# Turning the normalised x by transposing DMAs instead of by TensorE, from the fourth batch on

**Profiler page.** The page is one execution under the profiler, slowest core; times in us unless marked ns, Lnnn a source line. Parts: engine busy times, 40 slices in busy tenths (PEclk is TensorE's granted clock), DMA queues, the critical chain, the costliest instruction groups (busy, mean ns, idle before and its releaser), DMA issues.

```text
span 1459.9 us, 26532 instructions
## 1 busy us (share of the span) xinstructions
PE 1361.1 (93%) x10084; PEld 779.4 (53%) x10084; DVE 1181.3 (81%) x1921; ACT 966.2 (66%) x2027; POOL 361.9 (25%) x454
## 2 busy tenths in 40 slices
PE   5899999999999999989999999999999319999999
PEld 5667777777766677654444444444444104444444
DVE  7978899999999988866888887888899998655441
ACT  7988989898989888764422224999889883222200
POOL 1555555555555555510111110000000000000000
PEclk9999999999999999999999999999999759999999
DMA  6011111212211111144333333766789999666632
GB/s 254 30 59 59 67 73 74 73 74 73 74 68 47 56 45 45 56 148 161 107 136 117 129 118 137 253 242 242 253 309 321 405 394 358 226 234 237 219 101 87
DMA packets 101567, 224.89 MB, mean 154 GB/s; under 512 B 8768, under 2 KB 21184, under 8 KB 99776
## 3 DMA queue, kind: packets, MB, share of 16 engines
q1 hardware_dynamic: 100864, 219.00, 42.1%
q10 hardware_dynamic: 576, 4.19, 0.8%
HBM read 140.32 MB, written 82.84 MB: 153 GB/s over the span
## 4 chain that ended last, share of the span: by engine, by line
PE 33%; DVE 10%; issue 6%; ACT 5%; DMA 2%; SPq 0%; POOL 0%; POOLq 0%; ACTq 0%; DVEq 0%
PE ffn_banks L1322 17%; PE ffn_banks L1300 16%; DVE qg L1647 4%; ACT qg L1434 2%; DVE ffn_peaks L1524 2%; DMA ffn_ring<-gates_dram 2%; ACT ffn_ring L1438 1%; ACT ffn_rest L1379 1%; DVE ffn_rest L1645 1%; DVE ffn_ring L1625 1%; DVE ffn_rest L1624 0%; DVE ffn_wide L1517 0%; DMA signs_dram<-qg 0%; ACT ffn_ring L1362 0%; DVE ffn_rises L1522 0%
## 5 line engine op out<-in xcount | busy, mean ns | idle before, releaser
L1300 PE MATMUL ffn_banks<-ffn_wide,ffn_rest 128*128 128x512 f16 x2304 | 498.6, 379 | 1.4 <-DVE ffn_wide L1517 1.4
L1300 PEld LDWEIGHTS ffn_banks<-ffn_wide,ffn_rest 128*128 128x128 f16 x2304 | 225.5, 98 | 274.4 <-issue 2.0
L1322 PE MATMUL ffn_banks<-ffn_rest,ffn_wide 128*128 128x512 f16 x1152 | 248.8, 379 | 0.8 <-DVE ffn_wide L1682 0.8
L647 ACT ACTIVATE qg<-score_banks,neg_max 128x128 f32<-128x128 f32 (+1 forms) x512 | 208.4, 463 | 5.0 <-DVE neg_max L518 5.0
L1322 PEld LDWEIGHTS ffn_banks<-ffn_rest,ffn_wide 128*128 128x128 f16 x1152 | 112.6, 98 | 136.8 <-DVE ffn_wide L1682 1.1
L421 POOL TENSOR_TENSOR qg<-qg,per_sum 128x256 f32<-128x256 f32 x127 | 110.1, 867 | 232.7 <-DVE per_sum L522 232.7
L1477 ACT ACTIVATE ffn_u_steps<-ffn_ring,ffn_scales 128x1024 int16<-128x1024 f32 x48 | 55.0, 1148 | 151.3 <-DMA ffn_ring<-ups_dram 133.6
L1379 ACT ACTIVATE ffn_rest<-ffn_banks,ffn_row_back 128x1024 f32<-128x1024 f32 x66 | 72.8, 1104 | 90.4 <-PE ffn_banks L1300 86.8
L423 POOL TENSOR_TENSOR qg<-qg,per_sum 128x512 f32<-128x512 f32 x127 | 132.6, 1044 | 0.0
L647 ACT ACTIVATION_READ_ACCUMULATOR qg<-score_banks,neg_max 128x1 f32 x512 | 128.6, 251 | 0.0
L656 ACT ACTIVATE pt<-ring_banks 128x512 f32<-128x512 f32 x128 | 72.5, 622 | 30.1 <-PE ring_banks L798 30.1
(11 more groups left out here) (204 smaller groups left out, 2659.6 us busy)
## 6 DMA issues: line engine op xcount, KB each, us to landing
ffn_ring<-ups_dram SPq DMA_DIRECT2D x44, 512.0 KB, 5.9
ups_dram<-ffn_rest SPq DMA_DIRECT2D x42, 512.0 KB, 3.7
ffn_wide<-ups_dram SPq DMA_DIRECT2D x13, 1024.0 KB, 14.0
gates_dram<-ffn_rest SPq DMA_DIRECT2D x24, 512.0 KB, 2.6
ffn_ring<-gates_dram SPq DMA_DIRECT2D x24, 512.0 KB, 4.8
signs_dram<-qg SPq DMA_DIRECT2D x24, 512.0 KB, 4.5
qg<-signs_dram SPq DMA_DIRECT2D x48, 256.0 KB, 7.5
ffn_rest<-w_parts_dram SPq DMA_DIRECT2D x36, 256.0 KB, 4.5
```

The lines of the kernel that those rows point to most:

```text
L647: last = act.activation(prob[:, s % 2, h, lo:hi], score_banks[:, h, lo:hi], ACT.Exp, bias=neg_max[:, s % 2, part, h:h + 1], accum_out=row_ ...
L1300: last = pe.matmul(banks[:, pair_of(s), half, :], w[:, m % 2, wp, c, :], xq[:, xp, n, c, :], start=(k == 0), stop=(k == 3 * DC - 1))
L1322: last = pe.matmul(down_banks[:, g % 2, t, :], oq[:, g % 2, op, m, t * P:(t + 1) * P], w_down[:, wp, wk, c], start=(start and k == 0), sto ...
```

**Old kernel.**

| what | before |
|---|---|
| time, median of 3 runs | 1463.59 us (1463.09 to 1463.71) |
| profiled execution, its time | 1461.69 us |
| its span | 1459.9 us |
| TensorE busy | 1361.1 us (93%) |
| VectorE busy | 1181.3 us (81%) |
| ScalarE busy | 966.2 us (66%) |
| GpSimd busy | 361.9 us (25%) |
| mean granted TensorE clock | 0.978 of full |
| plain DMAs of 256 KB, issue to landing | 4.5 us and 7.5 us (two groups) |

**Reference program.**

```python
x = x + xattn(_layernorm(x), ctx, ctx, Wq, bq, Wk, bk, Wv, bv, Wo, bo)   # x, ctx: (16, 256, 512) f32
...
q = (Q @ Wq.T + bq).reshape(bs, n, H, HD).transpose(0, 2, 1, 3)          # Q is the normalised x
k = (K @ Wk.T + bk).reshape(bs, n, H, HD).transpose(0, 2, 1, 3)          # 16 heads of 32
q, k = rope(q), rope(k)
scores = where(causal, q @ k.T / sqrt(HD), -inf)
out = softmax(scores) @ v
...
x = x + ffn(_layernorm(x), w_gate, w_up, w_down)                          # 512 -> 1536 -> 512, quantised
```

**Modification.** From batch 3 on (FROM_TOKENS) step xn writes the normalised tile into the bank of the ring that XT held, so no TensorE instruction is left in XT, which keeps its place in the list only to allot the bank. xthi and xtlo make the halves there with tokens on the partitions, into a new buffer xs, and SyncE issues one transposing DMA per tile (256 KB of f16) from xs into xt. The steps XT, xn, xthi, xtlo, bn and cthi take other places in the lists. The load of the next x waits for the two fills of XT. In the feed-forward stage, and between the stages, some semaphores are merged; that and the lists of the first batch are cut here.

```diff
--- before.py
+++ after.py
@@ -39,6 +39,7 @@
 MG, MU, MD = range(3)
 RING = 4
 GATE_LAG = 3
+FROM_TOKENS = 3
 JOINS = ((0, 3), (3, 2)) + tuple((5 + n, 1) for n in range(8))
 SUM_SCALE = 2.0 ** -17
 HEADROOM = 2.0 ** 4
@@ -71,12 +72,12 @@
         return part if pattern is None else part.rearrange(pattern, **axes)
 
 
-PE_LINE = ("S0 PT3-1 V1 YT0-2 PV3-1 QK3 S1 PT0 QK0+1 PV0 YT1-2 S2 O0-1 PT1 QK1+1 XT0+2 O1-1 WT PV1 S3 PT2 XT1+2 "
-           "QK2+1 V0+1 PV2")
-ACT_LINE = ("xn2_0-2 Vev0 pte3-1 exps0 xn2_1-2 othi3-1 xn0+2 ytev0-2 Vev1 raw3 pte0 exps1 othi0 cthi0+2 cthi1+2 "
-            "raw0+1 ytev1-2 exps2 pte1 xthi0+2 raw1+1 whi othi1 pte2 exps3 xthi1+2 xn1+3 raw2+1 othi2")
-DVE_LINE = ("otlo2-1 max0 rope2 wqb recip0 wqc otlo3-1 ctlo1+1 peak-2 max1 rope3 bn0+3 recip1 bn1+3 otlo0 max2 "
-            "x2_0-1 ctlo0+2 recip2 rope0+1 xtlo0+2 x2_1-1 wlo otlo1 max3 rope1+1 recip3 xtlo1+2 wqa+1")
+PE_LINE = ("S0 PT3-1 V1 YT0-2 PV3-1 QK3 S1 PT0 QK0+1 PV0 YT1-2 XT0+2 S2 O0-1 PT1 QK1+1 O1-1 WT PV1 S3 PT2 "
+           "QK2+1 V0+1 PV2 XT1+3")
+ACT_LINE = ("xn2_0-2 Vev0 pte3-1 exps0 xn2_1-2 othi3-1 cthi1+1 ytev0-2 Vev1 raw3 pte0 exps1 othi0 cthi0+2 "
+            "raw0+1 xn0+2 xthi0+2 ytev1-2 exps2 pte1 raw1+1 whi othi1 pte2 exps3 xn1+3 xthi1+3 raw2+1 othi2")
+DVE_LINE = ("otlo2-1 max0 rope2 wqb recip0 wqc otlo3-1 ctlo1+1 peak-2 max1 rope3 recip1 otlo0 max2 xtlo0+2 "
+            "x2_0-1 ctlo0+2 recip2 rope0+1 bn0+3 bn1+3 x2_1-1 wlo otlo1 max3 rope1+1 recip3 wqa+1 xtlo1+3")
 POOL_LINE = "stat+2 stat2-2 norm3-1 norm0 wdeq res-1 norm1 norm2"
 GATE_STEPS = ("wqa", "wqb", "wqc", "wdeq", "WT", "whi", "wlo")
 
...
@@ -205,6 +206,7 @@
         minus_half = buf("minus_half", [P, TT], F32)
         shift = buf("shift", [P, TT], F32)
         xn = buf("xn", [P, TT, D], F32)
+        xs = buf("xs", [P, TT, 2, D], F16)
         xt = buf("xt", [P, 2, 2, DC, SEQ], F16)
         ones = keep["ones"]
         unread = buf("unread", [P, 2 * D], BF16)
@@ -277,12 +279,13 @@
         filled = [sem(f"filled{b}") for b in range(RING)]
         emptied = [sem(f"emptied{b}") for b in range(RING)]
         x_hi, c_hi, c_ready, heads_hi = sem("x_hi"), sem("c_hi"), sem("c_ready"), sem("heads_hi")
+        x_turned = [sem(f"x_turned{t}") for t in range(TT)]
         raw_used, rotated = sem("raw_used"), sem("rotated")
         scored, max_ready, exped, sums_ready = sem("scored"), sem("max_ready"), sem("exped"), sem("sums_ready")
         normed, half_normed, last_filled, last_exped = sem("normed"), sem("half_normed"), sem("last_filled"), sem("last_exped")
         w_in, w_rounded, w_hi = sem("w_in"), sem("w_rounded"), sem("w_hi")
         w_dequantised, parts_stored = sem("w_dequantised"), sem("parts_stored")
...
 
         x_tiles = io["x"].rearrange("b (t p) d -> b p t d", p=P)
@@ -302,7 +305,10 @@
         @block.sync
         def _(sp):
             def load_x(i):
-                if i > 0:
+                if i > FROM_TOKENS:
+                    for t in range(TT):
+                        await_full(sp, "XT", t, i - 1)
+                elif i > 0:
                     sp.wait_ge(xn_ready, 2 * i)
                 sp.dma_start(x_in[:, :, :], x_tiles[i]).then_inc(x_loaded, 16)
 
@@ -319,6 +325,14 @@
                 if i > 0:
                     sp.wait_ge(x2_ready, TT * i)
                 sp.dma_start(x_res[:, :, :], x_tiles[i]).then_inc(res_loaded, 16)
+
+            def turn_x(t, i):
+                if not FROM_TOKENS <= i < BATCH:
+                    return
+                await_full(sp, "QK", GROUPS - 1, i - 2)
+                await_free(sp, "XT", t, i)
+                sp.dma_start_transpose(xt[:, i % 2].rearrange("p s c t -> p (s c) t")[:, :, t * P:(t + 1) * P],
+                                       xs[:, t].rearrange("p s d -> p (s d)")).then_inc(x_turned[t], 16)
 
             def load_w(u):
                 if u > 0:
@@ -344,14 +358,16 @@
             load_c(4)
             load_x(3)
             for i in range(BATCH + 2):
-                if i >= 1 and i + 3 < BATCH:
-                    load_x(i + 3)
                 if 1 <= i <= BATCH:
                     load_res(i - 1)
                 if GATE_LAG <= i < IC + GATE_LAG:
                     load_w(i - GATE_LAG)
                 if i + 5 < BATCH:
                     load_c(i + 5)
+                turn_x(1, i + 2)
+                if i >= 1 and i + 3 < BATCH:
+                    load_x(i + 3)
+                turn_x(0, i + 2)
                 if 1 <= i - GATE_LAG <= IC:
                     u = i - GATE_LAG
                     await_free(sp, "WT", 0, u)
...
@@ -490,8 +506,11 @@
                 if name == "xtlo":
                     b, _ = BANK["XT", g, i, 0]
                     dve.wait_ge(x_hi, ACT_COUNT["xthi", g, i])
-                    dve.tensor_tensor(xt[:, i % 2, 1, :, g * P:(g + 1) * P], banks[:, b, :].rearrange("p (c o) -> p c o", c=DC),
-                                      xt[:, i % 2, 0, :, g * P:(g + 1) * P], ALU.subtract).then_inc(emptied[b], 1)
+                    if i >= FROM_TOKENS:
+                        dve.tensor_tensor(xs[:, g, 1, :], banks[:, b, :], xs[:, g, 0, :], ALU.subtract).then_inc(emptied[b], 1)
+                    else:
+                        dve.tensor_tensor(xt[:, i % 2, 1, :, g * P:(g + 1) * P], banks[:, b, :].rearrange("p (c o) -> p c o", c=DC),
+                                          xt[:, i % 2, 0, :, g * P:(g + 1) * P], ALU.subtract).then_inc(emptied[b], 1)
                 if name == "ctlo":
                     col = c_col(i)
                     dve.wait_ge(c_hi, ACT_COUNT["cthi", g, i])
@@ -613,10 +632,21 @@
                                    scale=inv[:, w_col:w_col + 1]).then_inc(hi_ready, 1)
                 if name == "xn":
                     act.wait_ge(stat_ready, i + 1)
-                    act.activation(xn[:, g, :], x_in[:, g, :], ACT.Identity, bias=shift[:, g:g + 1],
-                                   scale=rstd[:, g:g + 1]).then_inc(xn_ready, 1)
+                    if i >= FROM_TOKENS:
+                        b, n = BANK["XT", g, i, 0]
+                        act.wait_ge(emptied[b], n)
+                        act.activation(banks[:, b, :], x_in[:, g, :], ACT.Identity, bias=shift[:, g:g + 1],
+                                       scale=rstd[:, g:g + 1]).then_inc(filled[b], 1)
+                    else:
+                        act.activation(xn[:, g, :], x_in[:, g, :], ACT.Identity, bias=shift[:, g:g + 1],
+                                       scale=rstd[:, g:g + 1]).then_inc(xn_ready, 1)
                 if name == "xthi":
                     b = await_full(act, "XT", g, i)
+                    if i >= FROM_TOKENS:
+                        if i > FROM_TOKENS:
+                            act.wait_ge(x_turned[g], 16 * (i - FROM_TOKENS))
+                        act.activation(xs[:, g, 0, :], banks[:, b, :], ACT.Copy).then_inc(x_hi, 1)
+                        continue
                     act.activation(xt[:, i % 2, 0, :, g * P:(g + 1) * P], banks[:, b, :].rearrange("p (c o) -> p c o", c=DC),
                                    ACT.Copy).then_inc(x_hi, 1)
                 if name == "cthi":
@@ -721,7 +751,7 @@
                             last = pe.matmul(banks[:, b, k:k + 1], ones[:, :], sums[:, at:at + 1], start=(j == 0),
                                              stop=(j == len(parts_of) - 1))
                     last.then_inc(filled[b], 1)
-                if name in ("XT", "YT", "WT"):
+                if name == "XT" and i < FROM_TOKENS or name in ("YT", "WT"):
                     b = open_bank(name, g, i)
                     if name == "XT":
                         if i == 0:
@@ -746,7 +776,10 @@
                     if g == 0:
                         pe.wait_ge(c_ready, 2 * (i + 1))
                         for t in range(TT):
-                            await_free(pe, "XT", t, i)
+                            if i < FROM_TOKENS:
+                                await_free(pe, "XT", t, i)
+                            else:
+                                pe.wait_ge(x_turned[t], 16 * (i - FROM_TOKENS + 1))
                     cols = slice(g * P, (g + 1) * P)
                     for m, src in ((MQ, xt), (MK, ct)):
                         last = three(banks[:, b, m * SEQ:(m + 1) * SEQ],
...
```

More of the change, by code:

```diff
@@ L124 @@
 PE_BEGIN = ("MX0 XT0 XT1 QK0 QK1 S0 MX2 QK2 MX1 QK3 XT0+1 S1 XT1+1 V1 V0 QK0+1 PT0 S2 PV0 PT1 QK1+1 S3 PV1 XT0+2 "
-            "XT1+2 MX3 PT2 QK2+1 V0+1 PV2")
+            "XT1+2 MX3 PT2 QK2+1 V0+1 PV2 XT1+3")
 ACT_BEGIN = ("sumw0 sumw1 xn0 xn1 xthi0 cthi0 hi1 hi0 cthi1 xthi1 hi2 hi3 sumc+1 raw0 sumw2 sumw3 raw1 xn0+1 xn1+1 "
              "exps0 hi4 raw2 cthi1+1 cthi0+1 raw3 xthi1+1 hi5 xthi0+1 Vev1 exps1 Vev0 xn0+2 raw0+1 pte0 sumc+2 "
-             "othi0 exps2 pte1 raw1+1 xn1+2 othi1 xthi0+2 sumc+3 xthi1+2 exps3 pte2 cthi1+2 cthi0+2 raw2+1 othi2 "
-             "xn1+3")
+             "othi0 exps2 pte1 raw1+1 xn1+2 othi1 xthi0+2 sumc+3 xthi1+2 exps3 pte2 cthi0+2 raw2+1 othi2 "
```

(40 more changed lines are left out.)

**Estimate beforehand.** TensorE was taken to set the attention stage's pace. 11.4 us for the transposes plus 2 for GpSimd's earlier normalisation less 4.5 given back made about 9 us saved: 1455 us, range 1449 to 1466.

**Effect.** Change in run time: +0.17%.

The changed kernel takes 1466.44 us (median of 18 runs, 1464.51 to 1468.83) against 1463.53 us of the kernel before (18 runs): the ratio is 1.0017, with a 95% interval of 1.0011 to 1.0024. It is slower, by 2.9 us, where 9 us less had been forecast.

The account below looks back on a forecast made before the run.

Parts of the forecast that it names:

- a group of four transposes: Attention stage, batches 3 to 15: 26 turns of x leave TensorE, 0.44 us each, a ceiling of 11.4 us saved.
- the transposing DMAs to be hidden: Attention stage: some 20 us lie between issue and the reading matmuls, so plain-DMA times of 4.5 to 7.5 us would not show.
- The rival of DMAs of 22 us each: Two make 44 us a batch against 36; TensorE waits 8 us in 13 batches, about 1568 us; slower in all 0.17.
- the term for what the other engines give back: Attention stage: TensorE's fills wait for buffers ScalarE and VectorE free; 4 to 5 us lost, about 0.35 us a batch.
- second term: VectorE's two bn_stats go behind a reciprocal, GpSimd's normalisation starts earlier, TensorE's waits for it may shrink; 2 us gained.
- ScalarE's normalisation and rounding of x ahead of the third exponential: On ScalarE, a 0.89 us normalisation and the rounding replace one context casting; reason for taking off 4 to 5 us.
- The slack of 8 to 11 us in 100: Attention stage, 300 to 400 us: VectorE busy 91.83, ScalarE 88.63 of 100 us, so both were to follow TensorE.

**Why the prediction was wrong.**

**The main cause.** The removed transposes did save their time, 0.88 us in a batch, and the rearranged lists gave back 1.1 us: TensorE takes 0.27 us more from the third group's scores (S2) to the end of the second group's turns of the probabilities (PT1), 0.33 us more in the third group's turns (PT2) and 0.55 us more in the fourth's (PT3), so the period of a batch went from 37.51 to 37.73 us. One part is shown by a run: with VectorE's two bn steps (the statistics of the next x) taken out of the stretch between the third reciprocal and the fourth maximum, and x loaded a batch sooner for that, the kernel took 1460.83 us in place of 1466.44, so these 1.5 us of VectorE cost 5.6 us. No row of the changed kernel's waits names a load of x, so the gain is put down to the place of bn.

**What held.** The prediction took a group of four transposes for 0.44 us, 11.4 us in all, because TensorE sets the pace. That is right: with three of the four left out of the kernel before and nothing else moved, 8.6 us of matmuls, it took 9.0 us less (1454.34 against 1463.35 us). It took the transposing DMAs to be hidden: they land 4.0 us after their issue, and with plain DMAs in their place the kernel took 1466.41 us, the same. The rival of DMAs of 22 us each did not come; its period of 36 us is 37.5.

**The step that failed** is the term for what the other engines give back, "about 0.35 us a batch", less the 2 us of its second term, or 0.2 us a batch net; it measured 1.1 us. It named one of the causes, ScalarE's normalisation and rounding of x ahead of the third exponential, and missed two:

- The second term, the bn steps behind the reciprocal, was booked as a gain of 2 us. Only the first of the two had stood ahead of the reciprocal (at 308.79 us, the reciprocal at 309.61, the second at 309.69). GpSimd's waits did shrink, from 8.1 to 6.2 us in 500. But the steps were not followed to where they went: a stretch of VectorE on which PT2 (through wlo, which empties a bank that PT2 takes), the fourth exponential (through the maximum) and so PT3 depend. From the third reciprocal to the fourth exponential it is 8.38 us (means of batches 3 to 12), and 8.29 us where the transposes were left out under the old lists; with the bn steps out it is 7.91.
- The turn of x (XT) issues no matmul any more, but it still takes a bank of PSUM, and it moved to another place among the fills. A fill waits for the emptying of the fill four places ahead, so the waits behind it were dealt anew: the output projection (O0) now waits 0.83 us for ScalarE's raw step, which empties the projection QK0+1, and PT3 waits in every second batch for ScalarE's emptying of V (Vev0), 0.30 us. In the batches between, PT3 waits for GpSimd's normalisation, up to 0.59 us, and that wait goes when the bn steps are moved.

The time from one group's exponentials to the next one's, start to start on ScalarE (means of batches 3 to 12, us), shows where the saving went:

| kernel | 1st to 2nd | 2nd to 3rd | 3rd to 4th | 4th to the next 1st |
|---|---|---|---|---|
| before | 9.39 | 6.97 | 12.07 | 9.17 |
| three of four transposes left out, old lists | 9.40 | 6.96 | 11.70 | 8.84 |
| changed | 9.39 | 7.41 | 11.86 | 9.21 |
| changed, bn steps out of the stretch | 9.38 | 7.54 | 11.42 | 9.11 |

Under the old lists the saving comes in the last two columns. The changed kernel loses it in three: 0.44 us from the second to the third exponential, and most of what the last two had gained. From the second to the third exponential ScalarE stands idle for 0.03 us of 7.41 (0.23 of 6.97 before), so its own longer list sets that time. The slack of 8 to 11 us in 100 of VectorE and ScalarE, read from their busy shares, was a mean; in this stretch ScalarE had next to none.

**How the waits are tied.** With the raw step one step later on ScalarE the kernel took 1473.47 us, 7.0 us more; with it one step sooner 1465.05 us, 1.4 us less, although O0's wait fell by 7.3 us in total. Behind O0 PT1 takes the banks that ScalarE's ytev1, which comes after the normalisation and rounding of x, and VectorE's subtraction (xtlo0) empty: with the raw step sooner it waits 0.8 us in 500 for the first, and with the bn steps moved too 0.8 and 1.5 us for the two. With wlo ahead of VectorE's residual step x2_1, PT2's wait for wlo went and the time rose to 1470.47 us: x2_1, pushed back, empties the bank of another part of PT2, and the maximum came later.

**What stays open.** In the best of these runs, with the bn steps moved and the raw step sooner, 1459.94 us, S2 to the end of PT1 (5.79 us) and PT3 (1.89 us) still take 0.7 us a batch more than before the change. ScalarE runs there almost without a pause from the evacuation ahead of the second exponential to the one behind the third, and the normalisation and rounding of x lie within; that the kernel would gain if they stood elsewhere was tried by no run. For PT3 the one run that gave it its old bank made PT0 longer and decided nothing. The semaphores merged in the feed-forward stages were not tried alone either: behind the last store of x2 the two profiled kernels with the old code took 824.0 and 824.6 us, the nine with the new 824.2 to 826.4, so up to about 1 us may be theirs, or chance.

**What to carry to other kernels.**

When a step leaves an engine that sets the pace, ask what the freed time runs into: list, for the steps next to it, which buffer each reuses and what empties it, before and after the reordering. A place in a ring of buffers is a dependence even where the step that holds it issues nothing. A step that is moved off one engine's wait must be followed to the stretch that it lands in, where a busy share averaged over the stage says little of the slack.

**What the runs showed of the hardware.**

A transposing DMA of 256 KB from one place in SBUF to another keeps SyncE's queue for 1.23 us, where a plain load of 512 KB takes 0.38 us, and lands 4.0 us after its issue:

```profile
L334 SPq DMA_TRANSPOSE xt<-xs x26: 1231/1232/1394, 79.4 to 542.2; - x26
...
DMA to landing us min/median/max: 3.1/4.0/5.2
```

A plain DMA of the same bytes at the same place keeps the queue for half as long, and lands no sooner (4.4 us in the median):

```profile
L334 SPq DMA_DIRECT2D xt<-xs x26: 599/602/692, 79.2 to 542.3; - x26
```

The DMA share of 300 to 400 us rose from 0.22 to 0.33 and the packets of the page from 101567 to 129023 with the change, and no costly group of instructions became longer with it but the rope's first product, told below: VectorE's maximum took 680 ns and takes 679, ScalarE's exponential 519 and 501. The Trainium skill, SBUF — State Buffer, section "SBUF: two separate sides", says that a DMA and a compute engine do not contend for SBUF; these rows agree. The Trainium skill, VectorE: DVE Perf Modes, section "The three transpose paths", gives 390 ns for a 128x128 turn on TensorE and 1309 ns by DMA, and so has TensorE ahead; here a turn holds TensorE for 0.11 us, and eight by DMA take 4.0 us together, outside every engine's list.

VectorE and GpSimd hold each other up. In the changed kernel's timeline the rope's first product on VectorE, 1.2 us elsewhere, takes 2.96 us when GpSimd's addition to x_res runs, and ends 1.08 us behind that addition's end. The other way round, GpSimd's product, 0.61 us at 311.54 us, takes 1.49 us beside the rope's:

```profile
306.41 2.35 POOL L424 TENSOR_TENSOR x_res<-x_res,bias_row 128x1024 f32<-128x1024 f32 x1
...
306.88 2.96 DVE L526 TENSOR_TENSOR turns<-qg,tables 128x1024 f32<-128x1024 f32 x1
...
318.63 1.18 DVE L526 TENSOR_TENSOR turns<-qg,tables 128x1024 f32<-128x1024 f32 x1
...
318.79 1.49 POOL L437 TENSOR_TENSOR qg<-qg,per_sum 128x256 f32<-128x256 f32 x1 [4.08 <-DVE per_sum L541]
```

The Trainium skill, SBUF — State Buffer, section "SBUF: two separate sides", speaks of an exclusive lock on a port pair that the two engines share, and the times look like one. It was so in both kernels, on another step of the rope each: its two long steps together took 2.37 us in the mean before and take 2.40 us now (100 to 600 us), so it explains little of the difference.
